# New unit orders on all engines, six places for copied weights and early small biases in a top-2 expert kernel

### What does this kernel compute?

```python
h = layernorm(x) * ln_g + ln_b
h_norm = (h - h.mean(1)) * rsqrt(h.var(1) + 1e-08)
se = subj_emb[subject_ids]
hyp = relu(se @ hyp_w1 + hyp_b1) @ hyp_w2 + hyp_b2
sty = relu(hyp @ sty_w1 + sty_b1) @ sty_w2 + sty_b2
gamma, beta = split(sty, 2)
h = h_norm * (softplus(gamma) + 1e-08) + beta
gates, idx = top_k(softmax(h @ router_w), 2); gates = gates / gates.sum(-1)
# for each of a token's two experts e:
hid = relu(h @ exp_w1[e] + exp_b1[e])          # 128 -> 512
y += gate[e] * (hid @ exp_w2[e] + exp_b2[e])   # 512 -> 128
return x + y
```

### What was edited?

All four orders are new. From about tile 28 on, where no routing is left, TensorE repeats `tu`, `sp` of the tile before, `fa`, `fb`. ScalarE repeats `ev ra rb`, VectorE `yb wc`. On VectorE the choosing and placing of group 0 (`ch0`, `pl0`) stand ahead of units of groups 1 and 2 that were ahead of them. On GpSimd returns 0 to 5 now stand ahead of send 32, where returns 0 to 4 stood behind send 39, and the rest is shifted likewise. The copied weights have six places in place of four. The load of the expert's first biases is issued after group 3's input in place of after the first weights, and TensorE's turning of these biases (`bb0`) comes earlier.

```diff
--- before.py
+++ after.py
@@ -34,50 +34,50 @@
 PE_ORDER = """
-hp0 hp1 hp2 hp3 tr0 hp4 tr1 lg0 bk0 tr2 bk1 ps0 tr3 lg1 bb0 ps1 bk2 lg2 ps2 bk3 lg3 tr4 ps3 tu0 tu1 fa0 tu2 fb0 fa1 tu3 lg4 fb1 sp0
-fa2 bk4 fb2 sp1 tu4 fa3 tr5 fb3 sp2 tu5 fa4 sp3 fb4 tu6 ps4 fa5 sp4 fb5 tu7 fa6 fb6 sp5 tu8 fa7 sp6 fb7 fa8 fb8 sp7 tu9 sp8 tu10
-fa9 lg5 fb9 tu11 bk5 fa10 tr6 fb10 sp9 tu12 fa11 ps5 fb11 sp10 tu13 fa12 sp11 fb12 tu14 fa13 fb13 sp12 tu15 fa14 sp13 fb14 tu16
-tr7 fa15 tu17 lg6 fb15 sp14 fa16 sp15 fb16 tu18 bk6 fa17 sp16 fb17 tu19 ps6 fa18 tu20 fb18 sp17 fa19 sp18 fb19 tu21 fa20 fb20 sp19
...
-tu35 fa33 fb33 sp32 fa34 sp33 fb34 tu36 tu37 fa35 sp34 fb35 tu38 fa36 fb36 sp35 fa37 tu39 sp36 fb37 tu40 fa38 fb38 sp37 fa39 tu41
...
+hp0 hp1 hp2 hp3 tr0 hp4 tr1 bb0 lg0 bk0 tr2 ps0 bk1 lg1 tr3 ps1 tr4 lg2 bk2 ps2 bk3 lg3 tu0 ps3 fa0 fb0 tu1 tr5 sp0 tu2 fa1 fb1
+tu3 fa2 sp1 fb2 fa3 tu4 fb3 sp2 fa4 tu5 fb4 tu6 sp3 fa5 fb5 tu7 sp4 fa6 bk4 fb6 lg4 tu8 sp5 fa7 sp6 fb7 fa8 fb8 sp7 sp8 tu9 ps4
+tu10 fa9 bk5 fb9 lg5 tu11 fa10 fb10 tu12 sp9 fa11 fb11 tu13 sp10 ps5 tr6 fa12 fb12 tu14 sp11 fa13 fb13 tu15 sp12 fa14 fb14 tu16
+sp13 fa15 fb15 tu17 sp14 fa16 fb16 tu18 sp15 lg6 bk6 fa17 fb17 tu19 tr7 sp16 fa18 fb18 tu20 sp17 ps6 fa19 fb19 tu21 sp18 fa20 fb20
...
+sp44 fa46 fb46 tu48 sp45 fa47 fb47 tu49 sp46 fa48 fb48 tu50 sp47 fa49 fb49 tu51 sp48 fa50 fb50 tu52 sp49 fa51 fb51 tu53 sp50 fa52
...
 ACT_ORDER = """
-hs1 sd0 hs2 sd1 za0 hs3 tb0 za1 so0 sq0 tb1 sd2 sd3 sd4 sx0 sq1 sx1 za2 za3 rw0 rw1 bb0 sq2 sx2 sq3 rw2 sx3 rw3 za4 sq4 sx4 ev0 sd5
-ev1 ra0 ev2 rb0 ra1 za5 rb1 ev3 ra2 rw4 rb2 ev4 ra3 rb3 ev5 ra4 rb4 ev6 sq5 ra5 rb5 ev7 ra6 rb6 sx5 ev8 ra7 rb7 sd6 ra8 rb8 ev9
-ev10 ra9 za6 rb9 ev11 ra10 rw5 rb10 ev12 ra11 sd7 rb11 sq6 ev13 ra12 rb12 ev14 ra13 rb13 sx6 ev15 za7 ra14 ev16 rb14 ra15 rb15
...
+hs1 sd0 hs2 sd1 za0 hs3 za1 tb0 sq0 so0 tb1 sx0 sd2 sd3 bb0 sq1 za2 rw0 za3 sx1 sd4 rw1 sq2 za4 sd5 za5 sx2 sq3 sx3 rw2 rw3 ev0
+ra0 rb0 ev1 sq4 ev2 ra1 rb1 ev3 ra2 rb2 ev4 ra3 rb3 sx4 ev5 ra4 rb4 ev6 sq5 ra5 rb5 ev7 ra6 rw4 sx5 rb6 ev8 sd6 ra7 rb7 ra8 rb8
+ev9 ev10 ra9 rw5 rb9 ev11 ra10 rb10 ev12 za6 ra11 rb11 ev13 ra12 rb12 ev14 sd7 ra13 rb13 ev15 sq6 ra14 rb14 ev16 sx6 ra15 rb15
...
 DVE_ORDER = """
-oh0 hs0 st0 st1 rs0 st2 rs1 st3 ce0 st4 gm0 vt0 ce1 mx0 vt1 rs2 rs3 mx1 ch0 ce2 pl0 vt2 ce3 ch1 mx2 pl1 vt3 li0 ch2 mx3 pl2 wc0
-wc1 wc2 wc3 rs4 ch3 ce4 pl3 vt4 st5 mx4 wc4 rs5 li1 yb0 wc5 wc6 yb1 ch4 yb2 wc7 ce5 yb3 wc8 pl4 yb4 wc9 vt5 wc10 yb5 st6 yb6 wc11
-mx5 yb7 wc12 yb8 rs6 st7 wc13 ch5 wc14 yb9 ce6 wc15 yb10 pl5 yb11 wc16 vt6 wc17 rs7 yb12 mx6 yb13 wc18 ce7 wc19 yb14 ch6 yb15 wc20
...
+oh0 hs0 st0 st1 rs0 rs1 st2 ce0 st3 vt0 gm0 mx0 ce1 rs2 rs3 ch0 vt1 st4 pl0 mx1 ce2 rs4 st5 ch1 rs5 vt2 pl1 ce3 mx2 vt3 li0 ch2
+mx3 pl2 wc0 wc1 wc2 wc3 wc4 ch3 ce4 pl3 li1 yb0 wc5 yb1 wc6 vt4 ce5 mx4 yb2 wc7 yb3 wc8 yb4 wc9 vt5 st6 yb5 wc10 ch4 yb6 wc11 mx5
+yb7 pl4 yb8 rs6 st7 ch5 yb9 wc12 wc13 wc14 yb10 pl5 wc15 ce6 yb11 wc16 yb12 wc17 vt6 yb13 wc18 mx6 yb14 wc19 rs7 yb15 wc20 li2 ch6
+yb16 wc21 pl6 yb17 wc22 yb18 wc23 ce7 yb19 wc24 yb20 wc25 vt7 yb21 wc26 mx7 yb22 wc27 yb23 wc28 yb24 wc29 ch7 yb25 wc30 pl7 li3
...
-sn28 sn29 sn30 sn31 sn32 sn33 sn34 sn35 sn36 sn37 sn38 sn39 rt0 rt1 rt2 rt3 rt4 sn40 sn41 sn42 sn43 sn44 sn45 sn46 sn47 rt5 rt6
-rt7 rt8 rt9 sn48 sn49 sn50 sn51 sn52 sn53 sn54 sn55 rt10 rt11 rt12 rt13 sn56 sn57 sn58 sn59 sn60 sn61 sn62 sn63 rt14 rt15 rt16
+sn28 sn29 sn30 sn31 rt0 rt1 rt2 rt3 rt4 rt5 sn32 sn33 sn34 sn35 sn36 sn37 sn38 sn39 sn40 sn41 sn42 sn43 sn44 sn45 sn46 sn47 rt6
+rt7 sn48 sn49 sn50 sn51 sn52 sn53 sn54 sn55 rt8 rt9 rt10 rt11 rt12 rt13 sn56 sn57 sn58 sn59 sn60 sn61 sn62 sn63 rt14 rt15 rt16
 rt17 rt18 rt19 rt20 rt21 rt22 rt23 rt24 rt25 rt26 rt27 rt28 rt29 rt30 rt31 rt32 rt33 rt34 rt35 rt36 rt37 rt38 rt39 rt40 rt41 rt42
 rt43 rt44 rt45 rt46 rt47 rt48 rt49 rt50 rt51 rt52 rt53 rt54 rt55 rt56 rt57 rt58 rt59 rt60 rt61 rt62 rt63 rt64 rt65 rt66 rt67 rt68
 rt69 rt70
 """
-Y_RING, IN_RING = 24, 16
+Y_RING, IN_RING, W_RING = 24, 16, 6
 
 SHARED = 34
 
@@ -207,7 +207,7 @@
         gate = sb("gate", [P, TOPK, GROUPS * GT])
 
         tile_in = sb("tile_in", [P, NT, ROW])
-        w1_tile = sb("w1_tile", [P, 4, FF + FC])
+        w1_tile = sb("w1_tile", [P, W_RING, FF + FC])
         xT = sb("xT", [P, 2, P])
         hid = sb("hid", [P, 2, FC, P])
         y = sb("y", [P, Y_RING, D])
@@ -291,10 +291,11 @@
             load_x(2)
             sp.dma_start(bD[:, :], column(ln_b)).then_inc(norm_in, 16)
             sp.dma_start(w_router[:, :], router_w).then_inc(router_in, 16)
-            for g in range(3, GROUPS):
+            load_x(3)
+            sp.dma_start(b1raw[:, :], exp_b1.rearrange("e (c p) -> (e c) p", p=P)).then_inc(b1_in, 16)
+            for g in range(4, GROUPS):
                 load_x(g)
             sp.dma_start(of_expert[:, :, 0:FF], exp_w1.rearrange("e d f -> d e f")).then_inc(w1_in, 16)
-            sp.dma_start(b1raw[:, :], exp_b1.rearrange("e (c p) -> (e c) p", p=P)).then_inc(b1_in, 16)
             sp.dma_start(of_expert[:, :, B2_AT:W2_AT], exp_b2.rearrange("(a e) d -> a e d", a=1).to_broadcast([P, E, D])).then_inc(b2_in, 16)
             for e in range(E):
                 sp.dma_start(of_expert[:, e, W2_AT:WIDTH].rearrange("p (c d) -> p c d", c=FC), exp_w2[e].rearrange("(c p) d -> p c d", p=P)).then_inc(w2_in, 16)
@@ -482,7 +483,7 @@
             def relu(i, half):
                 act.wait_ge(hid_ps, 2 * i + 1 + half)
                 for c in (2 * half, 2 * half + 1):
-                    last = act.activation(hid[:, i % 2, c, :], pHid(i, c), ACT.Relu, bias=w1_tile[:, i % 4, FF + c:FF + c + 1])
+                    last = act.activation(hid[:, i % 2, c, :], pHid(i, c), ACT.Relu, bias=w1_tile[:, i % W_RING, FF + c:FF + c + 1])
                 last.then_inc(hid_sb, 1)
 
             def first_relu(i):
@@ -687,9 +688,9 @@
                 if begins_quad(i):
                     at_expert.update(zip(range(quad(i).start, quad(i).stop), nc.values_load_multi_w_load_instructions(
                         tile_of[0:1, 1, quad(i)], engines=[mybir.EngineType.DVE], min_val=0, max_val=(E - 1) * WIDTH, skip_runtime_bounds_check_because=IN_RANGE)[1]))
-                if i >= 4:
-                    dve.wait_ge(hid_sb, 2 * i - 6)
-                V.tensor_copy(w1_tile[:, i % 4, :], W[:, bass.ds(at_expert[i + LEAD], FF + FC)]).then_inc(w1_sb, 1)
+                if i >= W_RING:
+                    dve.wait_ge(hid_sb, 2 * (i - W_RING) + 2)
+                V.tensor_copy(w1_tile[:, i % W_RING, :], W[:, bass.ds(at_expert[i + LEAD], FF + FC)]).then_inc(w1_sb, 1)
 
             def tile_result(i):
                 if i == 0:
@@ -802,7 +803,7 @@
                 if used_before(i) >= 0:
                     pe.wait_ge(hid_sb, 2 * used_before(i) + 1 + half)
                 for c in (2 * half, 2 * half + 1):
-                    last = mm(pHid(i, c), w1_tile[:, i % 4, c * P:(c + 1) * P], xT[:, i % 2, :], start=True, stop=True)
+                    last = mm(pHid(i, c), w1_tile[:, i % W_RING, c * P:(c + 1) * P], xT[:, i % 2, :], start=True, stop=True)
                 last.then_inc(hid_ps, 1)
 
             at_expert = {}
```

More of the change, by code:

```diff
@@ L41 @@
-tu22 fa21 sp20 fb21 tu23 fa22 fb22 sp21 tu24 fa23 sp22 fb23 tu25 lg7 fa24 sp23 fb24 tu26 bk7 fa25 sp24 fb25 tu27 ps7 fa26 tu28
-fb26 sp25 fa27 sp26 fb27 tu29 fa28 tu30 fb28 sp27 fa29 sp28 fb29 tu31 fa30 fb30 sp29 tu32 fa31 sp30 fb31 tu33 tu34 fa32 sp31 fb32
-tu35 fa33 fb33 sp32 fa34 sp33 fb34 tu36 tu37 fa35 sp34 fb35 tu38 fa36 fb36 sp35 fa37 tu39 sp36 fb37 tu40 fa38 fb38 sp37 fa39 tu41
-sp38 fb39 tu42 fa40 fb40 sp39 fa41 tu43 sp40 fb41 tu44 fa42 fb42 sp41 fa43 tu45 sp42 fb43 tu46 fa44 fb44 sp43 fa45 tu47 sp44 fb45
@@ new lines @@
+tu3 fa2 sp1 fb2 fa3 tu4 fb3 sp2 fa4 tu5 fb4 tu6 sp3 fa5 fb5 tu7 sp4 fa6 bk4 fb6 lg4 tu8 sp5 fa7 sp6 fb7 fa8 fb8 sp7 sp8 tu9 ps4
+tu10 fa9 bk5 fb9 lg5 tu11 fa10 fb10 tu12 sp9 fa11 fb11 tu13 sp10 ps5 tr6 fa12 fb12 tu14 sp11 fa13 fb13 tu15 sp12 fa14 fb14 tu16
+sp13 fa15 fb15 tu17 sp14 fa16 fb16 tu18 sp15 lg6 bk6 fa17 fb17 tu19 tr7 sp16 fa18 fb18 tu20 sp17 ps6 fa19 fb19 tu21 sp18 fa20 fb20
+tu22 sp19 fa21 fb21 tu23 sp20 fa22 fb22 tu24 sp21 fa23 fb23 tu25 sp22 fa24 fb24 tu26 sp23 bk7 sp24 fa25 fb25 tu27 lg7 fa26 fb26
@@ new lines @@
+tu28 sp25 fa27 ps7 fb27 tu29 sp26 fa28 fb28 tu30 sp27 fa29 fb29 tu31 sp28 fa30 fb30 tu32 sp29 fa31 fb31 tu33 sp30 fa32 fb32 tu34
+sp31 fa33 fb33 tu35 sp32 fa34 fb34 tu36 sp33 fa35 fb35 tu37 sp34 fa36 fb36 tu38 sp35 fa37 fb37 tu39 sp36 fa38 fb38 tu40 sp37 fa39
+fb39 tu41 sp38 fa40 fb40 tu42 sp39 fa41 fb41 sp40 tu43 fa42 fb42 tu44 sp41 fa43 fb43 tu45 sp42 fa44 fb44 tu46 sp43 fa45 fb45 tu47
+sp44 fa46 fb46 tu48 sp45 fa47 fb47 tu49 sp46 fa48 fb48 tu50 sp47 fa49 fb49 tu51 sp48 fa50 fb50 tu52 sp49 fa51 fb51 tu53 sp50 fa52
@@ L49 @@
+fb52 tu54 sp51 fa53 fb53 tu55 sp52 fa54 fb54 tu56 sp53 fa55 fb55 tu57 sp54 fa56 fb56 tu58 sp55 fa57 fb57 tu59 sp56 fa58 fb58 tu60
```

(30 more changed lines are left out.)

### What did one profiled run look like?

One profiled execution on the slowest core, in us unless ns is written; L12 is line 12 of the kernel. 1 busy time (PEld: TensorE's weight loads), 2 busy tenths in 40 slices (PEclk: granted clock), 3 DMA queues, 4 the chain that ended last, 5 costly groups with the idle time before them and its releaser, 6 DMA issues.

```text
span 239.5 us, 5353 instructions
## 1 busy us (share of the span) xinstructions
PE 180.1 (75%) x1380; PEld 170.0 (71%) x1380; DVE 141.9 (59%) x599; ACT 142.1 (59%) x472; POOL 138.5 (58%) x155
## 2 busy tenths in 40 slices
PE   2616715537999998999998999999999999990000
PEld 1415605536999888998998989999999999980000
DVE  3899579877678787887568333333333333210795
ACT  2876421135667788777597666666666666640790
POOL 4000277777755776777767777777777763542000
PEclk9999999999999999999999999999999999997555
DMA  4799911125114611115521133655111111003995
GB/s 125 233 342 309 249 56 46 57 71 132 55 44 115 145 58 45 48 55 129 130 63 61 46 115 105 163 143 152 47 51 39 41 41 34 28 22 96 342 391 223
DMA packets 29483, 27.82 MB, mean 116 GB/s; under 512 B 5825, under 2 KB 22275, under 8 KB 29454
## 3 DMA queue, kind: packets, MB, share of 16 engines
q1 hardware_dynamic: 24590, 18.82, 28.3%
q0 software_dynamic: 4320, 8.43, 10.4%
q10 hardware_dynamic: 544, 0.22, 0.4%
HBM read 15.94 MB, written 11.97 MB: 117 GB/s over the span
## 4 chain that ended last, share of the span: by engine, by line
PE 60%; DVE 18%; ACT 7%; issue 5%; DMA 4%; SPq 3%; DVEq 0%; POOL 0%; POOLq 0%; ACTq 0%
PE ps L828 27%; PE ps L805 25%; ACT z L445 3%; PE ps L793 3%; DVE X L712 3%; ACT hid L485 3%; PE ps L761 2%; DMA W<-results 2%; DVE vz L588 2%; DMA X<-in_x_dram 2%; DVE zc L577 1%; DVE X L715 1%; PE ps L769 1%; DVE zsum L575 1%; PE ps L751 1%
## 5 line engine op out<-in xcount | busy, mean ns | idle before, releaser
L485 ACT ACTIVATE hid<-ps,w_tile 128x128 f32<-128x128 f32 x284 | 89.3, 373 | 42.5 <-PE ps L805 32.4
L386 POOL DMA_INDIRECT rows<-H,place x64 | 63.8, 998 | 48.7 <-DVE place L633 30.7
L393 POOL DMA_INDIRECT results<-y,tile_in x71 | 71.8, 1012 | 29.2 <-issue 17.4
L805 PE MATMUL ps<-xT,w_tile 128*128 128x128 f32 x568 | 86.0, 284 | 1.8 <-ACT hid L485 1.8
L828 PE MATMUL ps<-W,hid 128*128 x568 | 78.4, 282 | 0.8 <-ACT hid L485 0.6
L805 PEld LDWEIGHTS ps<-xT,w_tile 128*128 128x128 f32 x568 | 75.3, 197 | 3.7 <-ACT hid L485 2.6
L828 PEld LDWEIGHTS ps<-W,hid 128*128 128x128 f32 x568 | 69.8, 194 | 3.5 <-issue 1.7
L692 DVE COPY w_tile<-W 128x516 f32 x71 | 31.6, 447 | 43.5 <-ACT hid L485 41.9
L701 DVE TENSOR_TENSOR y<-ps,W 128x128 f32<-128x128 f32 x71 | 20.3, 286 | 29.3 <-PE ps L828 28.9
L480 ACT ACTIVATE xT<-ps 128x128 f32<-128x128 f32 x71 | 20.1, 283 | 4.1 <-PE ps L793 2.7
L793 PE MATMUL ps<-ident,tile_in 128*128 128x128 f32 x71 | 19.8, 283 | 2.8 <-ACT xT L480 1.4
(11 more groups left out here) (124 smaller groups left out, 142.1 us busy)
## 6 DMA issues: line engine op xcount, KB each, us to landing
tile_in<-rows SPq DMA_DIRECT2D x71, 64.5 KB, 2.6
W<-results SPq DMA_DIRECT2D x16, 256.0 KB, 5.2
X<-in_x_dram SPq DMA_DIRECT2D x8, 256.0 KB, 4.1
W<-in_L_cond_exp_w_dram SPq DMA_DIRECT2D x1, 2048.0 KB, 11.8
W<-in_L_cond_exp_w_dram SPq DMA_DIRECT2D x8, 256.0 KB, 5.0
out_dram<-X SPq DMA_DIRECT2D x8, 256.0 KB, 4.4
results<-y,tile_in POOLq DMA_INDIRECT x71, 2.3
rows<-H,place POOLq DMA_INDIRECT x64, 2.4
```

The lines of the kernel that those rows point to most:

```text
L386: pool.indirect_dma_start(out=rows[:, :], out_offset=bass.IndirectOffsetOnAxis(ap=place[:, g, k, i:i + 1], axis=0), in_=H[:, k, g, i, :], ...
L393: pool.indirect_dma_start(out=results[:, :], out_offset=bass.IndirectOffsetOnAxis(ap=tile_in[:, i, D:D + 1].bitcast(i32), axis=0), in_=y[: ...
L485: last = act.activation(hid[:, i % 2, c, :], pHid(i, c), ACT.Relu, bias=w1_tile[:, i % 4, FF + c:FF + c + 1])
L805: last = mm(pHid(i, c), w1_tile[:, i % 4, c * P:(c + 1) * P], xT[:, i % 2, :], start=True, stop=True)
```

### How long did it take before?

| | |
|---|---|
| median of 3 runs | 238.81 us (238.46 to 241.52) |
| profiled execution | 241.23 us, span 239.5 us |
| TensorE busy | 180.1 us, 75% |
| VectorE, ScalarE busy | 141.9 us, 142.1 us, 59% each |
| GpSimd busy | 138.5 us, 58% |
| first product of tile 0 starts | 56.1 us |
| chain that ended last, TensorE's share | 60% |

### What was predicted before the run?

TensorE was taken to bound the kernel from about 56 us to 213 us. Terms of 3 (late tiles), 2.5 (mixed routing) and 2.5 us (start) made 8 us off 238.8 us; predicted 231.0 us, range 227.0 to 235.5.

### Did it help?

Change in run time: -4.4%.

The changed kernel takes 229.43 us (229.08 to 230.2, 4 runs) where the kernel before takes 240.14 us (238.46 to 241.52, 4 runs): ratio 0.956, 95% interval 0.948 to 0.965. The profiled execution took 229.4 us with a span of 227.6 us, 11.9 us less than before. Executions of the kernel before lie in two groups, 238.5 to 240.1 us and 241.2 to 242.0 us, so its median moves between 238.8 and 241.5 us from one set of runs to the next, and its profiled execution (241.23 us) is of the upper group.

The account below looks back on a forecast made before the run.

Parts of the forecast that it names:

- the start: Before the first tile: VectorE chooses and places group 0 before mixing group 1, so sends and first tile start about 2.5 us earlier.
- The late pattern: Last 35 tiles on TensorE: the new unit order closes the holes, 0.06 to 0.11 us a tile, about 3 us.
- the hole: TensorE at 153.53 us: second product 0.22 us late, waiting for a ReLU with late input, once in every two tiles.
- The middle: 72 to 144 us, routing of groups 4 to 7 mixed in: even pattern with six weight places gives back 2 to 3 us.
- two windows after 72 us: Two 24 us stretches of TensorE with 187 and 188 records where 216 would fit, some 3 us empty in each.
- Six places: Six weight places, together with the even pattern, to give back 2 to 3 us in the mixed routing stretch.
- The risk that was named: In-order queues wait on each other, tiles 25 and on come late, TensorE idles; gain eaten, ending at 240 us.

### Why was the prediction right, and where its terms were off?

**The outcome and its cause.** 231.0 us with 227.0 to 235.5 us was forecast, 229.43 us was measured. The main cause is that TensorE, which sets the end from the first tile to the last, starts 4.2 us earlier, comes to its full rate 9.7 us sooner (its records start 0.11 us apart from 55.2 us on in place of 64.9 us) and loses less between its products. By the profiled executions the last product ends 11.7 us earlier: 4.2 us are there at tile 0, 1.5 us come up to tile 9, 3.0 us from tile 9 to tile 41, and 3.0 us from there to the end. Forecast was a sum of 8 us off 238.8 us: 2.5 for the start, 2.5 for the stretch in which routing is mixed in, 3 for the rest. The medians fell by 10.7 us, so the way of the change was right, and two of the three terms were too small. The steps (tile n is its transpose, TensorE's first operation on it):

| us | before | start and end pattern changed, middle old | changed kernel |
|---|---|---|---|
| tile 0 | 54.0 | 50.7 | 49.8 |
| tile 9 | 79.7 | 77.0 | 74.0 |
| tile 41 | 150.9 | 148.2 | 142.1 |
| last product ends | 215.1 | 210.2 | 203.4 |
| span | 239.5 | 234.1 | 227.6 |

**The start: right, sized low.** Forecast was that the sends begin 2.5 us earlier because VectorE chooses and places group 0 before it mixes group 1, and the first tile with them. The first send moved from 28.39 to 25.15 us. With the start changed alone, the kernel took 238.24 us against 241.5 us, and every later tile kept a lead of 2.9 to 3.0 us. In the changed kernel tile 0 is 4.2 us earlier, because the positions of group 3, for which TensorE waited 2.6 us with the start alone, also stand behind it there.

**The late pattern: the size right, the reading of the hole not.** The forecast read a hole of 0.22 us ahead of one second product and took it for every two tiles. That one was a wide one. It also read 1.95 us a tile from 174 records in 20 us; a window counts the record that began before it too, and from tile to tile it was 1.98 us. In the steady pattern the starts lose 0.07 us ahead of every other second product and 0.10 us between its first record and its second:

```profile
168.43 1.06 PE L805 MATMUL ps<-xT,w_tile 128*128 128x128 f32 x8
169.39 1.15 PE L828 MATMUL ps<-W,hid 128*128 x8
170.38 0.61 PE L805 MATMUL ps<-xT,w_tile 128*128 128x128 f32 x4
```

(0.96 and 0.99 us from start to start, where eight records need 0.89 us.) Given as the reason was a ReLU that ends too late. It fits the 0.07 us, but no wait stands in the trace for the 0.10 us, and its cause stays open. Both occur only where a second product follows a first product directly. Both are gone when only TensorE's and ScalarE's orders are made even from tile 43 on (each second product then is that of the tile two before the first product behind it): 1.90 us a tile in place of 1.98 us, 238.57 us against 241.5 us, and 2.3 us less from tile 44 to the end of the last product. In the changed kernel the stretch from tile 41 to the end of the last product takes 61.3 us in place of 64.3 us, so the forecast of about 3 us has the right size.

**The middle: the mis-sized term.** The sum gave 2 to 3 us to the whole stretch in which routing and tiles are mixed, read from two windows after 72 us. Start and late pattern changed together, with the old middle, took 235.48 us and the changed kernel 229.43 us; by their ratios to before (0.979 and 0.956) the new middle is worth 5 to 6 us, and 6.8 us by the end of the last product in the two traces. Of these, 0.9 us are at tile 0, 2.1 us between tiles 0 and 9 (24.2 us in place of 26.3 us), 3.1 us between tiles 9 and 41 (68.1 us in place of 71.2 us), about what was forecast, and 0.7 us behind tile 41.

The Trainium skill, page "Perfetto Trace Analysis", section "Identifying the Most-Contended Engine", says that the busy share of matmuls is a poor measure of headroom because they are pipelined. The trace agrees: from 72 to 96 us TensorE was "busy" 22.29 of 24 us before and 23.96 us after, a difference of 1.7 us, while the records went from 187 to 213, which is 2.9 us of work.

**What the sum left out: the rate of the first tiles.** The forecast put nothing down for TensorE's clock. Until 64.9 us before and until 55.2 us in the changed kernel its records start 0.21 us apart, behind that 0.11 us. From the turning of tile 0 to the step there are 43 records before and 24 in the changed kernel, so by an estimate from these numbers the earlier step saves 19 x 0.10 = 1.9 us, which is more than the 1.5 us gained between tiles 0 and 9. With start and late pattern changed and the old middle, the step comes at 63.1 us, 51 records behind tile 0; against that the changed kernel saves about 2.7 us. In the three traces with both the new start and the new middle the step comes at 53.9 to 56.2 us, in the five others at 62.1 to 64.9 us, so in these eight traces it goes with the orders. TensorE had been busy without a gap for 5.4 us before it in the changed kernel and for 9.0 us in the kernel before. What sets the moment is not shown.

**Six places: no gain up to tile 41.** The forecast named them beside the even pattern in the middle. With four, and each copy one result later, the changed kernel turns tile 40 at 137.8 us in place of 137.9 us. Its median is still 2.0 us higher (231.39 us), and in the traces nearly all of that is a fall of the granted clock behind tile 41. Whether the places have a part in that fall stays open.

**The risk that was named came in small.** Forecast as the way to lose was that in-order queues wait on each other, with tiles 25 and on late. Tiles 25 to 40 were not late. But TensorE had to wait for tile 41: its rows wait for the last send (126.5 us), its landing (2.4 us), eight fills (9 us) and its own load (2.0 us), and TensorE idles 2.2 us. TensorE has become fast enough that this chain, and not TensorE, sets tile 41 at 142.1 us. Moving four returns of GpSimd behind the last send did not cure it (230.39 us, last send only 0.35 us earlier), because VectorE places group 7 no sooner than 116.8 us; TensorE still waited 1.5 us. The wait can be shortened only where the chain has length: the placing of group 7, the eight sends of 1.27 us each, or the fills; that was not tried.

### What carries over to other kernels?

Size an order change on in-order engines by counting records in every stretch against the rate of a full stretch (here 9 records a microsecond), and include the first stretch after the start; busy time hides about half of a loss between products (22.29 of 24 us busy with 31 records missing), and all of it where the records themselves come slower (4.00 of 4 us busy with 20 records in place of 37). When stretches are changed one at a time, look at what each can reach: the start and the end pattern added up, but the middle changed alone gained 2.5 us and, behind the right start, 5 to 6 us. Before taking work out of a queue ahead of a critical item, check when that item's input is ready, or the queue only idles there.

### What did the runs show of the hardware?

A short wait can cost TensorE twice. After an idle of 2.35 us at tile 41, in the changed kernel with four places for the copied weights, the granted clock was 0.66 and then 0.50 over the next 4 us, and the 17 records up to tile 42 took 3.65 us in place of the changed kernel's 2.17 us; after 2.67 us, in the kernel with only the middle changed, it was 0.50 likewise, with eleven records in 2 us. After 2.2 us in the changed kernel's profiled execution and after 1.5 us with four returns moved behind the last send it stayed at 1.00. Clock 0.50 is 1.2 GHz and 1.00 is 2.4 GHz. The Trainium skill, page "TensorE: Matmul & The Clock Gate", section "HAM oscillation — how this bites in real kernels", describes waits for a DMA after which the next matmuls run at the low clock; the trace of the kernel with four places agrees, with 9 and 11 records in two windows of 2 us, where a full one at clock 1.00 holds 20 or 21.

A granted clock of 1.00 in the profile is to be checked against the spacing of the records. Before 64.9 us in the kernel before and 55.2 us in the changed one the column says 1.00, but fp32 records of 128 columns start 0.21 us apart and last 0.42 us, as at granted clock 0.50; behind it they start 0.11 us apart and last 0.275 us.

A queue of indirect DMAs on GpSimd has a firm price: mostly 0.96 to 0.98 us for a send or return (1.4 us at most) and 0.30 us to the next, 1.31 us from start to start on average. 135 of them make about 176 us. In the changed kernel GpSimd is full from 25 to 193 us, with one hole of 0.6 us, and only then waits for results. An estimate from these numbers: with its first send at 25.2 us it could start its last return at about 200 us at the soonest, where it starts it at 204.2 us. So GpSimd is only some 4 us from being the bound itself, and a faster TensorE alone would gain little more.
